# A gated cross-attention layer: the prologue reordered, its first weights loaded by head, and the rows of x weighed by two engines

### Which function is being tuned?

```python
def reference(x, ctx, mask, g_xattn, g_ffn, position_bias, ln_weight, w_q, w_k, w_v, w_out, w_ffn, w_ffn_scale, ffn_bias):
    # x, ctx: (8, 128, 512) f32; mask (8, 128, 128), true = attended; position_bias (32, 128, 128)
    # w_q, w_k, w_v: (4096, 512); w_out: (512, 4096); w_ffn: (512, 512); 32 heads of 128
    def attention(hidden, kv):
        n = hidden * rsqrt(mean(hidden ** 2, -1) + 1e-5) * ln_weight
        q, k, v = [(t @ w.T).reshape(8, 128, 32, 128) for t, w in ((n, w_q), (kv, w_k), (kv, w_v))]
        score = einsum('bqhd,bkhd->bhqk', q, k) + position_bias[None]
        score = softmax(where(mask[:, None], score, -inf), -1)
        score = where(mask[:, None], score, 0.0)
        return hidden + einsum('bhqk,bkhd->bqhd', score, v).reshape(8, 128, 4096) @ w_out.T
    def ffn(y):
        return einsum('bsi,oi->bso', y, w_ffn * w_ffn_scale) + ffn_bias
    x = x + tanh(g_xattn) * attention(layernorm(x), ctx)
    return x + tanh(g_ffn) * ffn(layernorm(x))
```

### Which lines change?

Only the prologue changes. The order of TensorE's steps is another: K(0,0) comes among the ctx transposes, the fourth value step V(3) among the x transposes, K(1,0) ahead of the Q steps of head 1. The first Q and K weights are loaded head by head, the first K head from ScalarE's queue; ctx comes in five loads, `load_v(1)` ahead of `load_o(0)`. Each row of x is transposed from a tile of its own; odd rows are weighed as before, even rows are scaled straight from the raw x by ScalarE and multiplied by the norm's weights by GpSimd, and their normalisation in `acc` comes later. The units of V(1) are transposed and split ahead of those of the next Q and K, and the transposed probabilities of head 0 are split ahead of them too. In the hunks of ScalarE, TensorE and VectorE's order, lines taken out are cut.

```diff
@@ -90,10 +90,11 @@
...
-    PROLOGUE = ([("CT", b) for b in range(B)] + [("K", 0, 0), ("K", 0, 1), ("V", 0), ("V", 1), ("V", 2)]
-                + [("XT", b) for b in range(B)]
-                + [("Q", 0, 0), ("Q", 0, 1)] + quarters("S", 0) + [("V", 3)]
-                + [("Q", 1, 0), ("Q", 1, 1), ("K", 1, 0), ("K", 1, 1)] + quarters("S", 1))
+    PROLOGUE = ([("CT", b) for b in range(4)] + [("K", 0, 0)] + [("CT", b) for b in range(4, B)] + [("K", 0, 1)]
+                + [("V", 0), ("V", 1), ("V", 2), ("XT", 0), ("XT", 1), ("V", 3)]
+                + [("XT", b) for b in range(2, 6)] + [("Q", 0, 0), ("XT", 6), ("XT", 7), ("Q", 0, 1)]
+                + quarters("S", 0)
+                + [("K", 1, 0), ("Q", 1, 0), ("Q", 1, 1), ("K", 1, 1)] + quarters("S", 1))
...
@@ -110,7 +111,7 @@
     PROLOGUE_UNITS = [("TK", 0, 0), ("TV", 0, 0), ("TV", 1, 0), ("TQ", 0, 0), ("TK", 1, 0), ("TQ", 1, 0),
-                      ("TQ", 0, 1), ("TK", 0, 1), ("TV", 0, 1), ("TV", 1, 1)]
+                      ("TV", 0, 1), ("TV", 1, 1), ("TQ", 0, 1), ("TK", 0, 1)]
     BODY_UNITS = [("TO", 0, 0), ("TO", 1, 0), ("TQ", 1, 1), ("TK", 1, 1),
...
@@ -170,11 +171,17 @@
...
         raw_o = raw[:, 6:8, :]
+        first_raw_q, first_raw_k = [[raw[:, n + s, :].rearrange("p (c n) -> p c n", n=P) for s in range(2)]
+                                    for n in (0, 2)]
         weight_f32 = sb("weight_f32", [P, 2, C, P], F32)
...
-        ctx_tile = [scores_area[:, b, :] for b in range(4)] + [raw[:, n, :] for n in (6, 7, 0, 1)]
+        ctx_tiles = [scores_area[:, 0:1, :], scores_area[:, 1:2, :], scores_area[:, 2:4, :], raw[:, 6:8, :],
+                     raw[:, 0:2, :]]
+        ctx_batches = [(0, 1), (1, 2), (2, 4), (4, 6), (6, 8)]
+        x_tile = ([scores_area[:, b, :] for b in range(4)] + [rows[:, 0, :], rows[:, 1, :]]
+                  + [raw[:, 6, :], raw[:, 7, :]])
         x_again = [raw[:, b, :] for b in range(B)]
...
         x_again_landed = [sem(f"x_again_landed{j}") for j in range(3)]
+        first_wk_landed = sem("first_wk_landed")
+        first_wq_landed = sem("first_wq_landed")
         wq_landed = sem("wq_landed")
...
@@ -295,6 +309,8 @@
...
             source = {"TQ": raw_q, "TK": raw_k, "TV": raw_v}[kind][:, :, s * P:(s + 1) * P]
+            if units is pro_units and unit in (("TQ", s, 0), ("TK", s, 0)):
+                source = (first_raw_q if kind == "TQ" else first_raw_k)[s]
             if kind == "TV":
...
@@ -338,23 +354,31 @@
...
-            for b in range(B):
-                sp.dma_start(ctx_tile[b], ctx_rows[b]).then_inc(ctx_landed[b], 16)
-                if b == 3:
-                    load_k(0)
+            def load_head(raw_head, source, s, landed):
+                for g in range(4):
+                    sp.dma_start(raw_head[32 * g:32 * (g + 1)].rearrange("p c (k a) -> p c k a", a=32),
+                                 source[0, g][:, :, 4 * s:4 * s + 4, :]).then_inc(landed, 16)
+            for n, (b, end) in enumerate(ctx_batches):
+                sp.dma_start(ctx_tiles[n], ctx_rows[b:end].rearrange("b p d -> p b d")).then_inc(ctx_landed[n], 16)
             load_v(0)
...
                              x[2 * j:2 * j + 2].rearrange("b p d -> p b d")).then_inc(x_landed[j], 16)
-            sp.dma_start(ln_row, ln_weight.partition_broadcast(P)).then_inc(ln_landed, 16)
+                if j == 1:
+                    sp.dma_start(ln_row, ln_weight.partition_broadcast(P)).then_inc(ln_landed, 16)
             sp.wait_ge(bank_full, pro.done(("CT", 7)))
-            load_q(0)
+            load_head(first_raw_q[0], wq_blocks, 0, first_wq_landed)
             sp.dma_start(mask_u8[:, :, :], mask.rearrange("b q k -> q b k")).then_inc(mask_landed, 16)
             sp.dma_start(pos[:, :, :], pos_pairs[0]).then_inc(pos_landed, 16)
+            load_head(first_raw_k[1], wk_blocks, 1, wk_landed)
+            load_head(first_raw_q[1], wq_blocks, 1, wq_landed)
             sp.dma_start(gates[:, 0:1], g_xattn.partition_broadcast(P)).then_inc(gates_landed, 16)
...
             sp.dma_start(scale_col[:, :], w_ffn_scale.partition_broadcast(P)).then_inc(scale_landed, 16)
+            sp.wait_ge(w_transposed, pro_units.done(("TV", 1, 0)))
+            load_v(1)
+            sp.wait_ge(bank_full, pro.done(("XT", 7)))
             load_o(0)
...
@@ -377,8 +401,6 @@
...
-            sp.wait_ge(w_transposed, pro_units.done(("TV", 1, 0)))
-            load_v(1)
             sp.wait_ge(w_transposed, pro_units.done(("TK", 1, 0)))
...
@@ -462,25 +484,33 @@
...
-            for unit in (("TK", 0, 0), ("TV", 0, 0), ("TV", 1, 0), ("TQ", 0, 0)):
+            def weigh_even_row(b):
+                pool.wait_ge(even_row_scaled, b // 2 + 1)
+                nc.gpsimd.tensor_tensor(x_tile[b], x_tile[b], ln_row, ALU.mult).then_inc(even_row_ready, 1)
+            for unit in (("TK", 0, 0), ("TV", 0, 0), ("TV", 1, 0)):
                 weight_lo(pro_units, unit)
+            pool.wait_ge(ln_landed, 16)
+            weigh_even_row(0)
+            weigh_even_row(2)
+            weight_lo(pro_units, ("TQ", 0, 0))
+            weigh_even_row(4)
+            weigh_even_row(6)
+            weight_lo(pro_units, ("TK", 1, 0))
             pool.wait_ge(mask_ready, 1)
-            pool.wait_ge(bank_full, pro.done(("CT", 7)))
+            pool.wait_ge(bank_full, pro.done(("XT", 7)))
             add_bias_and_mask(0, 16, pro.done(("CT", 0)))
-            weight_lo(pro_units, ("TK", 1, 0))
             weight_lo(pro_units, ("TQ", 1, 0))
...
             normalize_probs(0)
+            weight_lo(pro_units, ("TV", 0, 1))
+            weight_lo(pro_units, ("TV", 1, 1))
+            transposed_probs_lo(0, 0)
+            transposed_probs_lo(0, 1)
             weight_lo(pro_units, ("TQ", 0, 1))
             weight_lo(pro_units, ("TK", 0, 1))
-            transposed_probs_lo(0, 0)
-            transposed_probs_lo(0, 1)
             add_bias_and_mask(0, 32, pro.done(("S", 1, 3)))
             normalize_probs(1)
-            weight_lo(pro_units, ("TV", 0, 1))
-            weight_lo(pro_units, ("TV", 1, 1))
...
@@ -560,6 +590,9 @@
...
+            for g in range(4):
+                nc.scalar.dma_start(first_raw_k[0][32 * g:32 * (g + 1)].rearrange("p c (k a) -> p c k a", a=32),
+                                    wk_blocks[0, g][:, :, 0:4, :]).then_inc(first_wk_landed, 16)
             act.wait_ge(eps_ready, 1)
...
@@ -618,62 +651,80 @@
...
+            def scale_even_row(b):
+                act.wait_ge(rms_ready, 2 * (b // HB) + 2)
+                nc.scalar.activation(x_tile[b], acc[:, b, :], ACT.Identity, scale=rms_scale[:, b:b + 1],
+                                     bias=rms_shift[:, b:b + 1]).then_inc(even_row_scaled, 1)
+            def sqrt_of_var(half):
                 cols = slice(half * HB, (half + 1) * HB)
...
+            def sqrt_of_rms(half):
+                cols = slice(half * HB, (half + 1) * HB)
                 act.wait_ge(var_ready, 2 * half + 2)
...
+            split_hi(pro, ("CT", 0))
+            split_hi(pro, ("CT", 1))
+            weight_hi(pro_units, ("TK", 0, 0))
+            split_hi(pro, ("CT", 2))
+            split_hi(pro, ("CT", 3))
+            split_hi(pro, ("K", 0, 0))
+            for b in range(4, B):
                 split_hi(pro, ("CT", b))
...
             weight_hi(pro_units, ("TV", 0, 0))
             weight_hi(pro_units, ("TV", 1, 0))
...
             split_hi(pro, ("K", 0, 1))
...
+            sqrt_of_var(0)
             split_hi(pro, ("V", 0))
...
+            sqrt_of_rms(0)
             normalize_x(1)
+            scale_even_row(0)
             split_hi(pro, ("V", 1))
...
+            normalize_x(3)
+            scale_even_row(2)
+            sqrt_of_var(1)
             split_hi(pro, ("V", 2))
...
+            sqrt_of_rms(1)
             split_hi(pro, ("XT", 0))
...
+            normalize_x(5)
             split_hi(pro, ("XT", 1))
...
+            weight_hi(pro_units, ("TQ", 0, 0))
+            scale_even_row(4)
+            split_hi(pro, ("V", 3))
             split_hi(pro, ("XT", 2))
...
+            normalize_x(7)
             split_hi(pro, ("XT", 3))
...
+            scale_even_row(6)
+            split_hi(pro, ("XT", 4))
+            split_hi(pro, ("XT", 5))
+            split_hi(pro, ("Q", 0, 0))
+            split_hi(pro, ("XT", 6))
+            split_hi(pro, ("XT", 7))
             weight_hi(pro_units, ("TK", 1, 0), pro.done(("K", 0, 1)))
...
             split_hi(pro, ("Q", 0, 1))
...
             nc.scalar.activation(tanhs[:, :], gates[:, :], ACT.Tanh).then_inc(tanh_ready, 1)
+            normalize_x(0)
+            normalize_x(2)
             exps(0, [0])
...
+            split_hi(pro, ("K", 1, 0))
             exps(0, [1])
...
+            split_hi(pro, ("Q", 1, 0))
+            normalize_x(4)
+            normalize_x(6)
+            weight_hi(pro_units, ("TV", 0, 1), pro.done(("V", 3)))
+            split_hi(pro, ("Q", 1, 1))
+            weight_hi(pro_units, ("TV", 1, 1), pro.done(("V", 3)))
```

(141 more changed lines are left out.)

30 lines of the change are left out of this document (removed).

### What did one profiled run look like?

One profiled execution on the slowest core, in us unless ns is written; L12 is line 12 of the kernel. 1 busy time (PEld: TensorE's weight loads), 2 busy tenths in 40 slices (PEclk: granted clock), 3 DMA queues, 4 the chain that ended last, 5 costly groups with the idle time before them and its releaser, 6 DMA issues.

```text
span 912.8 us, 17336 instructions
## 1 busy us (share of the span) xinstructions
PE 882.9 (97%) x5072; PEld 780.0 (85%) x5072; DVE 649.5 (71%) x1259; ACT 441.7 (48%) x1221; POOL 493.9 (54%) x442
## 2 busy tenths in 40 slices
PE   7798999999999999999999999999999999999878
PEld 5677989889898989889898988989898988989666
DVE  5867868677676867767686867767686867768573
ACT  4545635454453535354462546355453545446632
POOL 1137646556564656565564655556464655655950
PEclk9799999999999999999999999999999999999989
DMA  9454654353626344362725435362725435343302
GB/s 252 72 97 77 117 92 92 64 91 71 107 52 119 71 83 91 62 98 69 115 52 107 82 71 96 62 99 52 135 54 93 90 64 88 74 109 93 81 12 82
DMA packets 422786, 79.57 MB, mean 87 GB/s; under 512 B 405616, under 2 KB 409712, under 8 KB 422768
## 3 DMA queue, kind: packets, MB, share of 16 engines
q1 hardware_dynamic: 422768, 79.34, 44.2%
HBM read 60.43 MB, written 18.87 MB: 87 GB/s over the span
## 4 chain that ended last, share of the span: by engine, by line
PE 91%; DVE 4%; ACT 2%; issue 1%; POOL 1%; SPq 1%; DMA 0%; DVEq 0%; ACTq 0%; POOLq 0%
PE bank L794 77%; PE bank L823 6%; PE bank L824 6%; PE bank L785 1%; SPq L324 0%; DVE acc L1271 0%; DVE stats L1282 0%; ACT xT L569 0%; DMA raw<-in_ctx 0%; DVE neg_max L1017 0%; ACT qkT L569 0%; DVE found_max L1014 0%; DVE scores_area L1003 0%; DVE scores_area L1008 0%; ACT scores_area L612 0%
## 5 line engine op out<-in xcount | busy, mean ns | idle before, releaser
L794 PE MATMUL bank<-wvT,ctxT 128*128 128x256 f32 x1536 | 187.2, 283 | 0.2 <-DVE attn_sum L1034 0.2
L794 PEld LDWEIGHTS bank<-wvT,ctxT 128*128 128x128 f32 x1536 | 185.6, 192 | 0.5 <-DVE attn_sum L1034 0.4
L794 PE MATMUL bank<-xT,wqT 128*128 128x512 f32 x768 | 180.9, 391 | 1.5 <-POOL wkT L451 1.5
L794 PE MATMUL bank<-ctxT,wkT 128*128 128x512 f32 x768 | 180.6, 391 | 0.0
L794 PEld LDWEIGHTS bank<-ctxT,wkT 128*128 128x128 f32 x768 | 145.0, 189 | 30.2
L794 PEld LDWEIGHTS bank<-xT,wqT 128*128 128x128 f32 x768 | 143.8, 189 | 30.8 <-DVE scores_area L1008 1.7
L794 PE MATMUL bank<-woT,attnT 128*128 128x512 f32 x720 | 166.0, 390 | 0.0
L987 DVE TENSOR_TENSOR qkT<-bank,qkT 128x512 fp32r<-128x512 f32 x128 | 86.2, 683 | 101.5 <-ACT qkT L569 101.5
L794 PEld LDWEIGHTS bank<-woT,attnT 128*128 128x128 f32 x720 | 134.2, 188 | 27.2
L612 ACT ACTIVATE scores_area<-scores_area,neg_max 128x128 f32<-128x128 f32 x256 | 99.5, 390 | 40.0 <-DVE neg_max L1017 39.9
L569 ACT ACTIVATE qkT<-bank 128x512 fp32r<-128x512 f32 x128 | 75.7, 592 | 83.2 <-PE bank L794 80.5
(11 more groups left out here) (80 smaller groups left out, 1319.2 us busy)
## 6 DMA issues: line engine op xcount, KB each, us to landing
blocked_probs<-rows SPq DMA_DIRECT2D x64, 256.0 KB, 2.0
pT_f<-blocked_probs SPq DMA_DIRECT2D x256, 64.0 KB, 2.6
raw<-in_L_xattn_w_k SPq DMA_DIRECT2D x64, 128.0 KB, 3.1
raw<-in_L_xattn_w_v SPq DMA_DIRECT2D x64, 128.0 KB, 3.0
raw<-in_L_xattn_w_q SPq DMA_DIRECT2D x64, 128.0 KB, 3.1
raw<-in_L_xattn_w_out SPq DMA_DIRECT2D x128, 64.0 KB, 2.4
acc<-in_x SPq DMA_DIRECT2D x4, 512.0 KB, 5.4
pos<-in_L_xattn_position_bias SPq DMA_DIRECT2D x16, 128.0 KB, 2.1
```

Source lines behind the costliest of these rows:

```text
L794: last = nc.tensor.matmul(bank, stationary[s], moving[t], start=(m == 0), stop=(m == n - 1))
```

### How fast was the old version?

| | before |
| --- | --- |
| median of 3 runs, us | 913.84 (912.93 to 914.81) |
| profiled execution, us | 914.58 |
| its span, us | 912.8 |
| TensorE busy, us | 882.9 (97%) |
| VectorE, ScalarE, GpSimd busy, us | 649.5, 441.7, 493.9 |
| mean granted TensorE clock | 0.987 |

### What did the forecast say?

TensorE sets the end (882.9 of 912.8 us busy), so only the prologue and its handover can move the time. Terms -5 - 4.3 + 3.4 + 1 = -5, with caution -6: 907.8 us, range 902.5 to 912.5.

### Did it help?

Slower: a run takes 1.4% more time than it did.

The changed kernel takes 927.36 us (median of 4 runs, 926.56 to 928.59) against 914.27 us, the median of the kernel before with a fourth run added: ratio 1.0145, 95% interval 1.0133 to 1.0158, or 13.1 us more. In the profile after, TensorE is as busy as before (881.4 us against 882.9) and the loop's later passes are full in both (60.00 us busy of every 60 from 120 to 780), so the loss lies in the prologue and the first pass. The spans of the two profiled runs differ by 12.0 us (924.8 against 912.8): 13.0 are lost by the time the second head's Q projection starts in the first pass, and the tail gives 1.0 back.

A forecast was written before the change was run, and what follows sets the result against it.

The forecast's parts named there:

- TensorE's value steps begin near 17.5 us instead of 20.85, a gain of 3.: Prologue front: half the K bytes on their own queue and ctx without the K load start the values 3 us sooner.
- The x phase (the transposes of x's rows) gives 4 us, and the Q projection 1.: Prologue: 12.1 us before the Q projections shrink to 8, V3 not counted; Q projection at full clock gains about 1.
- The K split will wait for the landing: End of prologue: K split waits for the transposed probabilities; loop starts 21.5 us after first scores, not 18.1, losing 3.4.
- The loop's first pass loses its 2.73 us wait and its slow scores: Loop's first iteration: value weights ready early remove the wait at 84.85 and slow scores, a gain of about 4.3 us.
- less 1 for the clock: Ahead of the loop: a pause of 6 us costs perhaps 1 us in clock.
- a sixth was taken off as caution: Whole sum: -5 us became -6, for a front gain that may have been undercounted.
- The rival: Prologue's end: later landing behind weight loads, first iteration keeps its wait, front gain eaten, 916 us; chance of slower 0.07.

### Why was the prediction wrong?

It forecast 907.8 us, 6 less than before; the kernel takes 13.1 us more. The main cause of the outcome is order, on engines that take their work strictly one after the other: two pieces of work were put ahead of others that could have gone first, and one load was moved to a second DMA queue.

- The largest part: ScalarE makes the K split (it copies the second half of K for head 1 out of PSUM) only after the transposed probabilities of head 0, which come back from DRAM at 79.5 us. TensorE stands for 7.93 us, then runs the loop's first Q projections in 7.90 us instead of 5.71, at a granted clock of 0.55 from 80 to 90 us, mostly the lower of the two levels (1.2 and 2.4 GHz). With the split alone moved ahead again the kernel took 921.22 us: 6.1 of the 13.1 us.
- The first head of the K weights, loaded by ScalarE's queue, was issued by 3.5 us and used at 11.83. With that load alone back on SyncE's queue, behind 1 MB of ctx, it was used at 8.21 and the kernel took 923.62 us: 3.7 us.
- The first half of the first K projection stands between the transposes of ctx, which leaves the last ctx splits and the V weights behind it. With the K split and the K load both put back the kernel took 918.09 us, 3.1 over the kernel before on the same chip; with the ctx order undone as well, 914.18 against 914.25.

So these three account for the whole loss. The first two figures are differences to runs of the changed kernel made at another time and good to about 1 us each; the two put back together gave 9.3 us so reckoned, and 10.0 as excess over the kernel before. What else was changed brought no net gain or loss.

Step by step, with what the prediction put for each:

- *TensorE's value steps begin near 17.5 us instead of 20.85, a gain of 3.* They began at 28.31, a loss of 7.5. This is the step that failed most: it took half the bytes on a queue of their own for an earlier landing, and the K projection among the ctx transposes for free. But the DMA engines were full: their busy share was 0.80 in the first 10 us and 1.00 in the next. Between 6 and 8 us both queues moved data, the first two lines below from the changed kernel's DMA view (packets, MB, share of 16 engines); between 12 and 14 there was SyncE's queue alone (q1), nearly all of it V weights in the same small packets, the third line:

```profile
q1 hardware_dynamic: 301, 0.59, 81.8%
q10 hardware_dynamic: 452, 0.06, 18.1%
...
q1 hardware_dynamic: 1828, 0.32, 100.9%
```

  The 128-byte packets of the K head (q10) went at 226 a microsecond beside 2 KB packets of ctx, and such packets went at some 900 a microsecond alone. As an estimate by that rate the head's 2,112 packets are 2.3 us of work; they took 8.9 from the issue of the last part to the landing.

  The Trainium skill says in "DMA: Bandwidth & Descriptors", section "Issuing engines are not separate DMA queues", that DMAs of all engines run on the same 16 DMA engines and interleave, and that a second issuer saves only the time of issuing. The trace agrees: 2.80 us of issuing went from SyncE to ScalarE, and the landing came later. In section "Queues, rings and completion order" of "DMA: Bandwidth & Descriptors" the Trainium skill says that a DMA engine goes round between the queues packet by packet, a packet there being some 9 to 17 descriptors. The rows show two queues served side by side; what they count as packets are the single pieces of 128 bytes or 2 KB, and no run here shows the length of a turn.

  The half K projection among the ctx transposes was not free. It ran at little more than half speed (5.46 us for 12 matmuls against 3.01 for the next 12) with two more waits of 1.95 and 0.87 us behind it. With it alone moved back behind them, in the kernel with the K split and the K load put back, the values began at 20.11 us instead of 24.97.
- *The x phase (the transposes of x's rows) gives 4 us, and the Q projection 1.* They gave none. From the first value step to the first scores it took 27.5 us before, and 30.5 after with the 3.0 us of the fourth value step in it. The prediction took the 12.1 us of this phase for about 5 us of transposes and the rest for waiting; the waits were 5.4 us, seven for VectorE, and the transposes the other 6.7, five of the eight at 1.09 us each. The seven waits turned into one of 5.07 us for row 4: VectorE makes the factors of rows 4 to 7 behind the third value split and a weight transpose (44.4 us), and GpSimd splits a Q weight (1.38 us) ahead of that row. The Q projections' first half took 3.91 us for 12 matmuls, no better than before (6.73 for 24), and the second waited 1.74 for the last x split. Moving the factors and row 4 forward, in the kernel with the K split and the K load put back, removed the 5 us wait and no time: the phase stayed at 21.1 us to the first Q projection, as the time went to row 0, to the x splits and to slower matmuls. What bounds this phase beyond that was not settled; VectorE's statistics and ScalarE's two passes a row, which every row needs first, are candidates that no run tested.
- *The K split will wait for the landing, and the loop starts 21.5 us after the end of the first scores instead of 18.1, a loss of 3.4.* Right in mechanism and sign; the size was 22.9 and a loss of 4.8.
- *The loop's first pass loses its 2.73 us wait and its slow scores, a gain of 4.3, less 1 for the clock.* The wait and the slow scores were gone; the net was 2.3 us, not 3.3, since the Q projections behind the pause took 2.2 us more (7.90 against 5.71) instead of 1.
- The steps summed to 5 us less, and a sixth was taken off as caution, with no row behind it.
- The rival put the time at 916, should the probabilities land still later and the first pass keep its wait. Neither happened: they landed 18.1 us after the end of the first scores against 18.4 before, and the wait was gone.

By the end of the first scores the changed kernel was at 61.47 us, where the prediction had 46: 15.5 of the 19.6 us by which it missed lie in the first two steps.

### What carries over to other kernels?

Do not give a load of small packets that the first step needs a second queue while the first one holds bulk: it shares full DMA engines with everything there. Here it landed sooner in the bulk's own queue, behind 1 MB of it; a place ahead of all the bulk was not tried. When a step is moved forward in one engine's order, look at what stands behind it in the order of every engine that takes it, and at when its data land: an item that waits for DRAM belongs behind everything that is ready. A wait taken away in a phase whose engines are chained need not be time gained; measure from the phase's start to its end.

### What was not expected of the hardware?

- Issued by 3.5 us on a queue of its own the first K head was usable at 11.83 us; issued by 4.87 us behind 1 MB of ctx on the shared queue, at 8.21. Both loads are the same 256 KB.
- The first half of the first K projection took 5.46 us for 12 matmuls after an idle time of 5.81 us, and the next 12 took 3.01, in the changed kernel, while the granted clock of the stage from 10 to 20 us reads 1.00. The durations tell more there than that column does.
- Behind the pause of 7.93 us, in which the granted clock fell to 0.50 (1.2 GHz), the loop's first 24 matmuls took 7.90 us; with the pause gone they took 5.73. A long pause was not needed for it, though: behind waits of only 1.50 and 1.71 us the same 24 took 7.20 us in the kernel before with its K load on ScalarE's queue, and 7.36 in the one with the factors early, both at 0.50 from 74 to 76 us, while waits of 1.50 and 1.70 us left them at 5.71 and 5.73 in the kernel before and with the split moved ahead.
